# Four full-width products that nothing reads, ahead of three of the twelve turned inputs of a four-layer decoder

## What was changed

One call is added at three places of TensorE's program. The function is there already: each call of it issues four products of the 128x128 identity with the first 512 columns of HT, which hold the stage before's input, into bank 3. Nothing else of the program is changed.

```diff
@@ TensorE's program
             attention64("a1", HT3)
+            unread_products(4)
             layernorm_turn("x1")
             attention_flat("x1")
             pe.wait_ge(s["rest_loaded"], 16)
...
             experts("f1")
             centre_values()
+            unread_products(4)
             layernorm_turn("a2")
             attention2()
+            unread_products(4)
             layernorm_turn("x2")
             attention_flat("x2")
```

## The computation

```python
x = x + _L1_xattn_ref(_layernorm(x), ctx_1024, ctx_1024)        # "x1", flat cross attention, 16 heads of 8
x = x + _L1_ffn_ref(_layernorm(x), ...)                         # "f1", experts
x = x + _L2_attn_ref(_layernorm(x), Wq, Wk, Wv, Wo, lq1, ...)   # "a2", differential attention
x = x + _L2_xattn_ref(_layernorm(x), ctx_1024, ctx_1024, mask, ...)  # "x2", flat cross attention

def _L1_xattn_ref(Q, K, V):
    ...
    scores = jnp.einsum('bhqd,bhkd->bhqk', q, k) * scale
    attn = jax.nn.softmax(scores, axis=-1)
    out = jnp.einsum('bhqk,bhkd->bhqd', attn, v)
```

## Baseline

| What | Value |
| --- | --- |
| median of 3 runs | 993.64 us (993.36 to 994.18) |
| the profiled execution's own time | 992.86 us |
| its span | 991.0 us |
| granted TensorE clock, mean over the span | 0.835 |
| TensorE matmul busy | 700.9 us, 71% of the span |
| VectorE, ScalarE, GpSimd busy | 545.6, 326.4, 288.2 us |

### Its profile

The page is one execution under the profiler, slowest core; times in us unless marked ns, Lnnn a source line. Parts: engine busy times, 40 slices in busy tenths (PEclk is TensorE's granted clock), DMA queues, the critical chain, the costliest instruction groups (busy, mean ns, idle before and its releaser), DMA issues.

```text
span 991.0 us, 20127 instructions
## 1 busy us (share of the span) xinstructions
PE 700.9 (71%) x7951; PEld 499.3 (50%) x7951; DVE 545.6 (55%) x1224; ACT 326.4 (33%) x618; POOL 288.2 (29%) x358
## 2 busy tenths in 40 slices
PE   2777499988959999766897666665375479983050
PEld 2654144445648877545565444454375257762040
DVE  6674867755447666478446575586301434455421
ACT  1111365633210233454332553454021136551010
POOL 3222011113446655201145255001302212230615
PEclk9885699999979999978999685678578679997575
DMA  9200000000100000000041000000042600005162
GB/s 345 108 1 1 6 10 7 3 1 25 37 20 1 1 2 2 2 1 1 9 153 50 1 1 1 1 2 1 22 141 92 222 1 2 2 2 212 41 177 58
DMA packets 30637, 43.71 MB, mean 44 GB/s; under 512 B 8816, under 2 KB 22256, under 8 KB 30048
## 3 DMA queue, kind: packets, MB, share of 16 engines
q1 hardware_dynamic: 23872, 36.13, 10.6%
q0 software_dynamic: 1808, 4.07, 1.4%
q10 hardware_dynamic: 4880, 2.43, 0.9%
HBM read 34.58 MB, written 7.60 MB: 43 GB/s over the span
## 4 chain that ended last, share of the span: by engine, by line
issue 44%; PE 26%; POOL 12%; DVE 7%; POOLq 6%; DMA 2%; ACT 2%; DVEq 1%; ACTq 0%
PE PS L786 9%; POOL ln_rstd L1423 3%; POOLq L1547 3%; POOL X L1546 3%; PE PS L794 3%; POOLq L1422 2%; PE PS L847 2%; PE PS L813 2%; POOL hatm L1556 2%; PE PS L944 2%; PE PS L952 2%; PE PS L839 1%; POOL slots L1551 1%; POOL mx L1464 1%; POOL probs L1469 1%
## 5 line engine op out<-in xcount | busy, mean ns | idle before, releaser
L1421 POOL TENSOR_TENSOR ln_var<-ln_mv,eps_col 128x1 f32<-128x1 f32 (+1 forms) x66 | 16.5, 251 | 240.8 <-DVE ln_mv L1626 218.6
L786 PE MATMUL PS<-HT,arena 128*128 128x256 f32 x320 | 80.9, 404 | 1.9 <-ACT HT L1086 1.0
L893 PE MATMUL PS<-HT,wx 128*128 128x512 f32 x160 | 77.8, 612 | 1.6 <-ACT HT L1084 1.6
L1546 POOL TENSOR_TENSOR X<-X,arena 128x512 f32<-128x512 f32 x40 | 50.6, 1268 | 78.8 <-DVE arena L1619 78.7
L786 PEld LDWEIGHTS PS<-HT,arena 128*128 128x128 f32 x320 | 62.5, 201 | 15.6 <-issue 2.9
L379 PE MATMUL PS<-pack_const,H 128*128 128x128 f32 x96 | 20.2, 366 | 62.3 <-DVE H L1631 49.4
L1619 DVE TENSOR_TENSOR arena<-arena,PS 128x512 f32<-128x512 f32 x40 | 27.4, 686 | 60.4 <-ACT arena L1316 60.4
L1619 DVE TENSOR_TENSOR hatm<-PS,pack_const 128x512 f32<-128x512 f32 x64 | 41.0, 683 | 30.1 <-PE PS L786 30.1
L901 PEld LDWEIGHTS PS<-wx,arena 128*128 128x128 f32 x320 | 42.3, 195 | 26.5 <-issue 15.4
L1525 POOL TENSOR_TENSOR probs<-probs,rden 128x512 f32<-128x512 f32 x32 | 32.7, 1042 | 75.7 <-DVE rden L2052 75.1
L1316 ACT ACTIVATE arena<-PS 128x512 f32<-128x512 f32 x40 | 23.9, 598 | 78.5 <-PE PS L893 78.5
(11 more groups left out here) (403 smaller groups left out, 1706.8 us busy)
## 6 DMA issues: line engine op xcount, KB each, us to landing
arena<-in_w SPq DMA_DIRECT2D x16, 512.0 KB, 5.3
arena<-in_w SPq DMA_DIRECT2D x8, 1024.0 KB, 11.3
wx<-in_moe SPq DMA_DIRECT2D x20, 192.0 KB, 2.4
arena<-in_attn SPq DMA_DIRECT2D x1, 3072.0 KB, 16.4
slots<-hat SPq DMA_DIRECT2D x1, 2048.0 KB, 8.7
arena<-in_attn SPq DMA_DIRECT2D x1, 2048.0 KB, 7.6
probs<-slots SPq DMA_DIRECT2D x8, 256.0 KB, 4.3
outs<-hatm ACTq DMA_DIRECT2D x8, 256.0 KB, 3.4
```

The source lines that it names most:

```text
L786: mm = pe.matmul(PS[:, (2 * (n % 2) + i) if rope else n % 4, 256 * c:256 * c + 256], weight[:, f * P:(f + 1) * P], tokens, start=True, sto ...
L893: mm = pe.matmul(bank(2 * h + i), wx[:, p, i], HT[:, 512 * h:512 * h + 512], start=True, stop=True)
L1546: pool.tensor_tensor(x, x, moe_t[:, h], ALU.add).then_inc(s["m_added"], 1)
```

## Expected

Where the change acts, the bound was put not on TensorE but on its wait for a VectorE-GpSimd-VectorE chain, then engine-to-engine work at TensorE's clock. Terms +0.6, -1.3 and +1.8 summed to +1.1, so 994.7 us, range 990.8 to 998.2.

## Timing with the edit

Change in run time: +0.93%.

| What | Before | After |
| --- | --- | --- |
| median, us (6 runs each) | 993.5 (991.65 to 994.18) | 1002.86 (998.51 to 1005.26) |
| ratio, 95% interval | | 1.0093 (1.0071 to 1.0115) |
| the profiled execution's own time, its span | 992.86, 991.0 | 1005.26, 1003.4 |
| TensorE matmul busy, us | 700.9 | 721.2 |
| mean granted clock over the span | 0.835 | 0.829 |

The kernel became slower by 0.93%, 9.3 us. The execution that was profiled after is the slowest of the six, so its trace holds about 2.4 us more than the median.

A forecast was written before the change was run, and what follows sets the result against it.

The forecast's parts named there:

- The sum: Whole kernel: +0.6 at first cross attention, -1.3 at differential attention, +1.8 at second cross attention, together +1.1 us, 994.7 us.
- The price of four products: At each turned input, four products (eight matmul records) take about 3.6 us at full clock, about 7.2 at half.
- The first cross attention: Its eight transposes end 1.8 us later; the stretch behind starts at full clock, giving back 1.2 us; net +0.6.
- The differential attention: The 3.73 us gap holds the 3.6 us group, nothing is delayed, transposes and projections shorten; net -1.3 us.
- The second cross attention: Products begin at half clock, take about 5.4 us; transposes end 3.5 us later, about 1.7 given back; net +1.8.
- The way to the other side: Full clock lasts through all three stages' first slots, repaying about 2 us more per cross attention; 990.5 us; faster by over 0.2%: 0.17.

## Looking back

### Why the prediction was wrong

The forecast was plus 1.1 us, 994.7, within 990.8 to 998.2; the kernel took 1002.86 us, 9.3 us more than before.

The main cause is the place of the products in TensorE's queue at the two cross attentions: they stand ahead of eight transposes of which seven have their operands ready (before the change the eighth waited 1.59 us at the first cross attention and 0.87 at the second), on the chain that starts the stage. With the eight products of the cross attentions moved behind the transposes, into waits, and the four ahead of the differential attention left in place, the kernel took as long as before (ratio 1.0000, 0.9990 to 1.0010, against 1.0093 with all twelve ahead). The added work by itself had no net cost, and no net gain either.

The sum failed at what the clock gives back at the first cross attention, and at a loss behind that stage that it put at nothing; the other two places came out worse than forecast in the trace with all twelve products, less clearly in the times.

Step by step:

- The price of four products, 3.6 us at full clock, held: the group ahead of the first cross attention took 3.60 us, and the transposes were over 4.48 us after it began, against 4.7 forecast.
- The first cross attention, forecast as a delay of 1.8 us less 1.2 that a faster clock gives back, plus 0.6, is the first step that failed. The delay was about right: the transposes were over 1.6 us later after the stage's start (4.48 for 2.85). Of the 1.2 us to be given back 0.5 came: only the values products became faster (0.68 for 1.20 us); then TensorE waited 1.11 us, the clock fell, and from 426 to 434 us it was granted 0.50. The second scores came 1.2 us later, and the stage ended 1.6 us later.
- What the sum left out is what the products do behind the stage. Six records of unread products that stood ahead of the second experts before the change took 4.12 us instead of 2.74, as they met half clock. The four traces with products in the first cross attention all have 4.0 to 4.4 us there, wherever in that stage the products stand, and the four without have 2.74; why the clock is lower there is not shown. With the first cross attention's group alone the kernel lost 0.36% (0.18 to 0.54), 3.6 us, not 0.06%.
- The differential attention, minus 1.3 because the group was to fit at full clock into a wait of 3.73 us, failed on the clock that the group meets. With all twelve products it began at half clock, took 5.79 us, outlasted the wait, and the stretch from the experts' end to the end of the stage lost 1.0 us. Alone it made no difference that shows (ratio 0.9993, 0.9976 to 1.0011), but that interval still holds the gain of 1.3 us, so that it failed to come is read from the traces and not from the times. Where the clock happened to be full at its start, in the kernel with the eight others moved, the step did what was forecast: 3.60 us, transposes after a wait of 0.30 us, and the first scores 1.3 us sooner counted from the experts' end (12.27 for 13.56 us).
- The second cross attention, plus 1.8 as 3.5 of delay less 1.7 given back, was mis-sized in the traces. The products took 6.11 us rather than 5.4 and the transposes ended 4.0 us later (6.99 us after the stage's first instruction, 3.03 before). The clock did rise, but gave back 0.5 us by the first scores and 0.9 by the second rather than 1.7; the second scores came 3.0 us later, and the stage ended 4.4 us later, from its first scores on at a mean clock of 0.78 instead of 0.82. The 4.4 us are the most of three traces: with this group alone the stage took 3.2 us more than before, with both cross attentions' groups, where the products took 4.70 us, 2.4 more, and in four traces without the group ahead of the transposes it is 0.4 to 1.4 us longer than before too. By its time the group alone cost 0.22% (0.06 to 0.38), 2.2 us, which can't be told from 1.8.
- The way to the other side, full clock through the first slots of all three stages, didn't come: with all twelve products ahead of the transposes, TensorE's waits there were about as long as before and the clock fell in them.

With all twelve products the group ahead of the second cross attention began at a granted clock of 0.50, and the transposes behind it ran at full clock, eight in 1.04 us. The Trainium skill ("TensorE: Matmul & The Clock Gate", "What's actually happening") says that TensorE's default is the throttled state and that activity releases it. The trace agrees for this rise.

Two things stay open. The three groups alone cost 0.36, 0.22 and -0.07%, 0.51% in all, uncertain by about 0.3% when their intervals are added in squares, and the kernel with all three lost 0.93% (0.71 to 1.15); the two cross attentions together lost 0.70% (0.51 to 0.89). The gap of 0.42% between the three alone and all three is a little over its own uncertainty of 0.37%, so the losses seem to grow in company; no run shows how. And the last stage's 3.0 us stand in one trace only, that of the slowest of the six executions; they may be chance.

### What to carry to other kernels

Work added to hold TensorE's clock up has to stand where its queue waits for another engine, not ahead of an instruction whose operands are ready, and even there it won nothing in this kernel; read the wait in brackets beside that instruction before, and what the group takes at half clock. A faster clock pays only as long as it lasts: here it was gone behind waits of 1.13 and 1.11 us at the first cross attention, and outlasted one of 2.15 us at the second in two traces of three. So count the instructions that it reaches one by one, not a stretch's busy time. And work added in one stage can go with half clock on instructions behind it (4.0 to 4.4 us for 2.74 here), and the kernel before alone spread from 990.4 to 997.0 us over 35 runs, so a small change should be given a range of some microseconds.

### What was not expected of the hardware

The granted clock fell behind short waits. With the group ahead of the first cross attention in place TensorE worked through it and the transposes without a break, for 4.48 us, and then waits of 1.13 and 1.11 us with 0.68 us of work between were followed by score products at half clock (1.16 us; at full clock they take 0.69).

The clock at a given instruction changed from one execution to the next, by code that was the same up to there. The small product just ahead of the differential attention's group (L487) took 0.49 us, full clock, before the change and with the second cross attention's group alone, and 0.79 us, half clock, with the differential attention's group alone, four products or two; nothing ahead of it in TensorE's program differs in these four kernels. The same four products behind it took 3.60 us from full clock, in the kernel with the other eight moved, and 5.91 us from half.
